# Five engine loops of a delta-rule attention kernel: sixteen steps written out in the body instead of two

### What does this kernel compute?

```python
def _kda(q, k, v, g, beta):              # 32 heads of 128, 2 x 2048 tokens
    q = _l2norm(q) * scale; k = _l2norm(k)
    def step(St, inp):
        qt, kt, vt, gt, bt = inp
        St = St * jnp.exp(gt)[..., None]
        err = jnp.einsum('bhk,bhkv->bhv', kt, St)
        St = St + bt[..., None, None] * kt[..., None] * (vt - err)[..., None, :]
        ot = jnp.einsum('bhk,bhkv->bhv', qt, St)
        return (St, ot)
...
h = _layernorm(x, axis=-1) * (1 + ca) + sa
x = x + ga * _L0_attn_ref(h, ...)        # projections, short convolutions, _kda, gate, output product, feed-forward
h = _layernorm(x, axis=-1) * (1 + cb) + sb
x = x + gb * _L0_ffn_ref(h, L0_ffn_W1, L0_ffn_W2, L0_ffn_W3)
return x
```

### Which lines change?

`loop` gets a parameter `turns` of 16. The inner loop's body holds `min(16, 32)` steps, and the loop runs 2 times for each block instead of 16. Steps, their order, their buffers (`k % 2`) and their semaphores are as before, and so are the outer loop and the four filling steps.

```diff
-            def loop(eng, step, begin_block=None, end_block=None):
+            def loop(eng, step, begin_block=None, end_block=None, turns=16):
 
                 for i in range(-4, 0):
                     step(i, i % 2)
                 with eng.Fori(0, NO) as o:
                     if begin_block:
                         begin_block(o)
-                    with eng.Fori(0, HTOT // 2) as t:
-                        for par in range(2):
-                            step(o * HTOT + t * 2 + par, par)
+                    with eng.Fori(0, HTOT // min(turns, HTOT)) as t:
+                        for k in range(min(turns, HTOT)):
+                            step(o * HTOT + t * min(turns, HTOT) + k, k % 2)
                     if end_block:
                         end_block(o)
```

### What does the profiler show before the change?

One profiled execution on the slowest core, in us unless ns is written; L12 is line 12 of the kernel. 1 busy time (PEld: TensorE's weight loads), 2 busy tenths in 40 slices (PEclk: granted clock), 3 DMA queues, 4 the chain that ended last, 5 costly groups with the idle time before them and its releaser, 6 DMA issues. The chain is left out here.

```text
span 10877.7 us, 304396 instructions
## 1 busy us (share of the span) xinstructions
PE 9747.3 (90%) x104164; PEld 6683.4 (61%) x104164; DVE 7445.6 (68%) x13320; ACT 6861.0 (63%) x15797; POOL 3575.2 (33%) x5963
## 2 busy tenths in 40 slices
PE   4899999999999999999999899999989999997888
PEld 1566666666666666666666666666666666664333
DVE  2777777777777777777777777777777777774111
ACT  1667766677667667776676676777667666663121
POOL 0333333333333333333333333333333333331000
PEclk7899999999999999999999999999999999998989
DMA  1111111111111111111111111111111111111000
GB/s 33 44 34 33 33 33 33 33 35 33 33 34 33 34 32 34 35 34 34 32 33 33 32 34 33 34 34 34 33 32 34 32 34 33 33 33 39 8 8 12
DMA packets 513712, 346.63 MB, mean 32 GB/s; under 512 B 63136, under 2 KB 510752, under 8 KB 512816
## 3 DMA queue, kind: packets, MB, share of 16 engines
q1 hardware_dynamic: 511760, 328.31, 12.0%
q0 software_dynamic: 1088, 4.26, 0.1%
HBM read 289.94 MB, written 42.47 MB: 31 GB/s over the span
## 5 line engine op out<-in xcount | busy, mean ns | idle before, releaser
L1174 POOL TENSOR_TENSOR KB<-KB,tot 128x256 f32<-128x256 f32 x1290 | 1048.5, 813 | 4081.2 <-PE bank L601 4081.1
L1242 DVE SCALAR_TENSOR_TENSOR acc<-bank,hp,acc 128x510 f32<-128x510 f32 (+2 forms) x2331 | 1716.4, 744 | 122.9 <-ACT hnew L870 59.6
L1349 DVE TENSOR_TENSOR invT<-invT,bank 64x128 f32<-64x128 f32 x2576 | 740.3, 287 | 1222.1 <-PE bank L645 1204.6
L554 PE MATMUL bank<-hn,w_qkv 128*128 (+1 forms) x3108 | 1571.2, 629 | 1.5 <-issue 1.5
L1304 DVE COPY_PREDICATED BIG<-masks,bank 128x512 f32<-128x512 int32 x1032 | 1040.1, 1008 | 76.2 <-DVE BIG L1304 65.4
L887 ACT ACTIVATE Zm<-bank 64x128 f32<-64x128 f32 x2576 | 705.2, 274 | 521.6 <-PE bank L628 506.6
L628 PEld LDWEIGHTS bank<-invE,BIG 64*64 64x64 f32 x20624 | 703.6, 134 | 499.1 <-issue 437.0
L683 PE MATMUL bank<-U,KBt 128*128 128x128 f32 x2052 | 401.7, 324 | 638.2 <-issue 637.7
L645 PEld LDWEIGHTS bank<-invT,Zm 64*64 64x64 f32 x20608 | 724.6, 138 | 347.8 <-issue 299.3
L1316 DVE TENSOR_TENSOR QKF<-QKF,tot 128x512 f32<-128x512 f32 x1289 | 915.6, 710 | 16.6 <-PE bank L601 1.0
L601 PE MATMUL bank<-QKF,KB 128*64 128x64 f32 x20640 | 886.9, 228 | 0.6 <-DVE QKF L1322 0.4
(11 more groups left out here) (205 smaller groups left out, 21133.8 us busy)
## 6 DMA issues: line engine op xcount, KB each, us to landing
bb<-beta_rows SPq DMA_DIRECT2D x520, 128.0 KB, 4.2
states<-StC SPq DMA_DIRECT2D x288, 128.0 KB, 1.9
w_qkv<-in_L_attn_wk_dram SPq DMA_DIRECT2D x260, 128.0 KB, 2.2
w_qkv<-in_L_attn_wq_dram SPq DMA_DIRECT2D x260, 128.0 KB, 2.2
w_qkv<-in_L_attn_wv_dram SPq DMA_DIRECT2D x260, 128.0 KB, 2.1
StA<-states SPq DMA_DIRECT2D x259, 128.0 KB, 2.1
w_o<-in_L_attn_wo_dram SPq DMA_DIRECT2D x257, 128.0 KB, 2.1
w_fb<-in_L_attn_f_b_dram SPq DMA_DIRECT2D x260, 64.0 KB, 3.7
```

The costliest lines, as they stand in the source:

```text
L554: mm = eng.matmul(rows(BK["proj_" + "qkv"[n_]]), w_qkv[:, n_, k, :], hn_v[:, k, :, cols], start=(k == 0), stop=(k == KD - 1))
L1174: eng.tensor_tensor(e_, e_, t_.to_broadcast([P, C, P // (2 * m), m]), ALU.mult).then_inc(ev[f"kb_mul{s}"], 1)
L1242: eng.scalar_tensor_tensor(dst, rows(bk)[:, :, 0:BLK - sh], hp[par][:, w_:w_ + 1], dst, ALU.mult, ALU.add).then_inc(ev[("tap_" if t_ < 2 e ...
L1349: x_ = eng.tensor_tensor(o_, o_, ps[rw, :, h * QUART:(h + 1) * QUART].rearrange("p c (n m) -> p c n m", m=1 << s), ALU.subtract)
```

### How fast was the old version?

| what | value |
|---|---|
| median of three runs | 10878.16 us |
| profiled execution, its own time | 10879.51 us |
| its span in the trace | 10877.7 us |
| mean granted TensorE clock | 0.941 |
| TensorE matmuls busy | 9747.3 us (90%), 104164 instructions |
| VectorE busy | 7445.6 us (68%) |
| ScalarE busy | 6861.0 us (63%) |
| GpSimd busy | 3575.2 us (33%) |
| DMA queue q8, kind "instruction" | 852 packets, 13.96 MB |

### What was expected?

TensorE was taken to bound the middle phase, with holes at the inner loop's turns. Removing 112 turns of 6.4 us, about 710 us, gave a forecast of 10170 us, range 10080 to 10350 us.

### Faster or slower?

The kernel now needs 6.8% less time.

The changed kernel takes 10147.35 us (median of four runs, 10143.11 to 10154.2). The ratio to the kernel before is 0.9325, with a 95% interval of 0.9292 to 0.9359; it rests on four runs of each kernel, the fourth of the kernel before at 10916.38 us. Runs of a kernel over 1.5% above its fastest, at a lower granted clock, are left out of times and ratios; that concerns three runs of one experiment, named there. The profiled execution took 10143.78 us, its span is 10142.0 us, and the mean granted clock is 0.972.

What follows compares the result with a forecast made beforehand.

Steps and rivals of the forecast that it cites:

- TensorE sets the time, and the hole at the turn is on its path: Middle phase: TensorE bounds it, standing still 6.61 us ahead of line 683 where the inner loop turns back.
- The hole is the branch and the reading of instructions behind it: Inner loop's turn on TensorE: the 6.61 us hole, released by nothing shown, is the branch and instruction fetch.
- the instructions read per step to be the same: TensorE: work unchanged, and instructions read per step should stay the same; no size in us given.
- The hole costs twice, once as idle time and once as clock: Step behind the hole: clock 0.87 and 37.54 us, against 1.00 and 33.65 us in the body's second step.
- If all steps were like the good one, they would take 33.65 us: Body's second step: 33.65 us, VectorE busy 25.53 us and ScalarE 25.69 us, neither holding TensorE back.
- A turn costs 6.4 us, and 112 of them go: 710 us: TensorE's inner turns: some 770 us over 120, 6.4 us each; 112 go, saving about 710 us.
- the outer turns: Outer loop's turns: 4.97 us hole ahead of line 715 and slow matmuls, an estimated 130 us that stays.
- 255 steps: Line 683 from 361.9 to 9854.5 us: some 255 steps of 37.2 us, about 900 us too much against 33.65 us.
- The way to slower: Other four engines' longer bodies: each step waits for instructions, 256 times 4.4 us, ending near 11290 us; slower, chance 0.05.

Runs made afterwards that it cites:

- one experiment, named there: Sixteen-step bodies on SyncE, ScalarE, GpSimd and VectorE, TensorE keeping two, against the changed kernel: 10864.65 us; three more runs of 10967.77, 11058.61 and 11137.33 us left out.

### Why was the prediction right?

The main cause is TensorE's own turn of the inner loop. Its branch stood 6.67 us on average in 86 of the 120 turns before the change, while the instructions behind it were read, and the matmuls behind the hole then ran at the lower clock. The change leaves 8 such turns. The two steps around a long turn took 9.05 us more than two ordinary ones before and 8.17 us after, those around one of the 34 short turns 0.23 us: together 721 us of the 732.9 us by which the phase of the loops became shorter. With sixteen steps written out for TensorE alone the kernel took 10146.66 us, against 10147.35 us for the whole change; with sixteen written out on the other four engines alone it took 10864.65 us, a ratio of 0.9987 to the kernel before (0.9939 to 1.0035).

- **TensorE sets the time, and the hole at the turn is on its path.** Right. The phase of the loops became 732.9 us shorter, of 735.7 us in the whole span.
- **The hole is the branch and the reading of instructions behind it.** Right, as far as the trace shows it. The branch instruction itself stands, two packets of TensorE's instruction queue begin in every one of the 86 long ones, and none begins in the 34 that take 0.2 us, nor from there to the next branch. So a branch cost 0.2 us where nothing had to be read, and 6.67 us on average where something had. The prediction also took the instructions read per step to be the same; it is somewhat more now, 902 packets against 852, since the bodies behind the 34 short turns had read none.
- **The hole costs twice, once as idle time and once as clock.** Right. The two steps around a long turn took 9.05 us more than two ordinary ones, of which the branch is 6.67 us; most of the rest is slower matmuls: in the step behind one such turn the granted clock was 0.87 where it was 1.00 in mid-body, and the same four matmuls took 1.20 us behind the hole and 0.71 us in mid-body. Over the whole execution TensorE's busy time fell by 198.6 us with the same 104164 matmuls, an estimated 2.5 us for each of the 78 long turns fewer.
- **If all steps were like the good one, they would take 33.65 us.** Right. The prediction rested on single steps that followed a hole, where the other engines might have used the pause to catch up. Without pauses 226 steps run at a median of 33.66 us, and VectorE at 27.93 us of 33.67 us still does not hold TensorE back.
- **A turn costs 6.4 us, and 112 of them go: 710 us.** The sum came out right, the term is not what it was taken for. The mean was 6.55 us (86 x 9.05 + 34 x 0.23, over 120), but no turn cost that: it was 9.05 us or 0.23 us. The turns that stayed were not average ones either, but 8 long ones of 8.17 us. With so few left, the error is 14 us. That the mean came out so close is in part luck: the outer turns were put at 130 us and cost 84 us (7 x 12.04), and 255 steps were counted where there are 256, which is 33.67 us the other way. With bodies of four steps, where 56 turns stay, the same mean would have given 10878 - 64 x 6.4 = 10468 us; the chip took 10567.3 us, since all 56 were long. The prediction was right because nearly all turns went, not because the price of one was known.
- **The way to slower: the longer bodies of the other engines have to be read again, and every step waits 4.4 us for it.** The premise came true and the price did not. The second instruction queue went from 12 packets to 710, and ScalarE waits up to 3.9 us behind its own turn. With these four bodies alone made longer the ratio was 0.9987. ScalarE and VectorE wait at their own turns, not in every step, and were not what TensorE waited for.

The Trainium skill, page "Advanced Engine Details and Errata", section "ISA Cache", gives TensorE 128 KB for instructions, in lines of 16 KB; it also says "Only 2 cache lines!". The packets agree with the line: 14.78 MB in 902 packets is 16.4 KB each. Two steps take an estimated 115 KB (717 packets from 2000 to 9000 us in the changed kernel, some 204 steps, 3.5 for one, so seven for two). By the 128 KB a body of two would fit and a body of four would not; by two lines neither would. The trace agrees with the 128 KB for four steps, where all 56 turns are long, and only in part for two: behind the 34 short turns a whole body ran without a packet read, which two lines would not hold, and yet 86 of 120 turns were long. Nothing was read behind a short turn, and yet the next turn back in the block was a long one each time; what decides between long and short stays open.

### What carries over to other kernels?

Look for a hole of several us that nothing in the profile releases, at the same line, once in every loop body; then look at the branch instruction of that loop on that engine, and at the instruction packets beside it. Write out the steps for the engine that sets the time and whose body is long; here the other four bodies could have stayed short. Before a mean price per turn is multiplied by the turns that go, look whether the turns are of one kind: a longer body may also make every remaining turn a dear one.

### What did the runs show of the hardware that was not expected?

- The same branch took some 0.2 us or 6 to 7.8 us on TensorE with one and the same body of two steps; with four steps all 56 were long. In the kernel before, nine instruction packets were read behind each long one, none behind a short one, and two short ones never came in a row.
- The times of the kernels with two steps in TensorE's body spread more: 10817.94 to 10953.26 us over thirteen runs of the kernel before, against 10143.11 to 10154.2 us over four of the changed one. Whether the number of long turns differs from run to run is not shown; two traces had 86 and 83.
- The length of the long branch goes with the instruction packets that begin in it: with bodies of four steps 5.20 us with one and 6.69 us with two.
- TensorE ran 16 and 32 steps without a hole of over 1 us inside the body while its instructions were read: with 16 steps 717 packets from 2000 to 9000 us, 0.7% of the 16 DMA engines' time, beside a data queue at 13.8% there.
